# Criss-cross attention on 8 cores: the column stage in two halves of the columns, chunk by chunk

### What is the reference?

```python
q = einsum('nchw,oc->nohw', x, wq) + bq        # 64 channels
k = einsum('nchw,oc->nohw', x, wk) + bk        # 64 channels
v = einsum('nchw,oc->nohw', x, wv) + bv        # 512 channels
e_row = einsum('ncyx,ncyi->niyx', q, k)
e_col = einsum('ncyx,ncix->niyx', q, k)        # -1e30 where i == y
attn = softmax(concatenate([e_row, e_col], axis=1), axis=1)
a_row, a_col = attn[:, :96], attn[:, 96:]
out = einsum('niyx,ncyi->ncyx', a_row, v) + einsum('niyx,ncix->ncyx', a_col, v)
return gamma * out + x
```

### Which lines change?

The columns are taken in two halves of 12 blocks. In each half the order is chunk by chunk: 12 steps of chunk 0, 12 of chunk 1, and so on. The 12 weight blocks of a half are kept in `colw`, which has 14 slots (from 4), and the value tiles have 7 slots (from 11). Weight blocks are turned two steps ahead in the first pass of each half. The plane of a chunk is complete at the end of its pass in the second half and is stored there, in six requests (`OUT_RQ` 4, from 12).

```diff
-OUT_RQ = 12
+OUT_RQ = 4
-CS = 11
+CS = 7
-PAIR = CH * WIDE
+HB = NB // 2
 CE = 5
-CW = 4
+CW = HB + 2
+def column_step(t):
+    half, rest = divmod(t, CH * HB)
+    return rest // HB, half * HB + rest % HB
+def step_of(g, i):
+    return i // HB * CH * HB + g * HB + i % HB
+def turned_after(t):
+    g, i = column_step(t)
+    if g == 0 and i % HB + 2 < HB:
+        return i + 2
+    if g == CH - 1 and i < HB <= i + 2:
+        return i + 2
+    return None
...
-        colw = [at(f"colw{i}", [S, 2, BL], F16, COLW_AT + i * BLOCK) for i in range(CW)]
-        slots = [addr(t) for t in (wv_hi, wv_lo)] + [RING + k * COL_T for k in (5, 0, 1, 2, 3, 4, 6, 7, 8)]
+        weight_slots = [COLW_AT + i * BLOCK for i in range(4)] + [SPLIT + HALVES + i * BLOCK for i in range(8)]
+        weight_slots += [RING + 4 * COL_T + i * BLOCK for i in range(2)]
+        colw = [at(f"colw{i}", [S, 2, BL], F16, a) for i, a in enumerate(weight_slots)]
+        slots = [addr(t) for t in (wv_hi, wv_lo)] + [RING + k * COL_T for k in (5, 0, 1, 2, 3)]
...
             def load_col_tile(t):
-                j, g = divmod(t, CH)
+                g, i = column_step(WIDE * t)
                 if t >= CS:
                     sp.wait_ge(s_cavg, WIDE * (t - CS + 1))
                 sp.dma_start(col_tile[t % CS][:, :, :, :].rearrange("p l h c -> p l (h c)"),
-                             v_cols[g, :, j * WIDE * L:(j + 1) * WIDE * L, :]).then_inc(s_cin[t % CS], 16)
+                             v_cols[g, :, i * L:(i + WIDE) * L, :]).then_inc(s_cin[t % CS], 16)
...
                 if i + CE < NB:
                     act.dma_start(col_in[i % CE][:, :], col_exp_dram[:, i + CE, :]).then_inc(s_ein[i % CE], 16)
+                if i == 8:
+                    act.wait_ge(s_ravg, CH * NB)
                 if i >= CW:
-                    act.wait_ge(s_cavg, PAIR * ((i - CW) // WIDE + 1))
+                    act.wait_ge(s_cavg, step_of(CH - 1, i - CW) + 1)
...
             for g in range(CH):
-                act.wait_ge(s_ckept, STEPS - PAIR + WIDE * (g + 1))
+                act.wait_ge(s_ckept, step_of(g, NB - 1) + 1)
                 for i in range(NB // OUT_RQ):
                     act.dma_start(out_wide[g, i], planes[:, POS[g], i * OUT_RQ * BL:(i + 1) * OUT_RQ * BL])\
                         .then_inc(s_ost[g], 16)
...
-                if g < 2 and part and pair + 1 < NB // WIDE:
-                    col_weights_lo(WIDE * (pair + 1) + g)
+                if turned_after(t) is not None:
+                    col_weights_lo(turned_after(t))
...
-                if g < 2 and part == 0 and pair + 1 < NB // WIDE:
-                    turn_col_weights(WIDE * (pair + 1) + g)
+                if turned_after(t) is not None:
+                    turn_col_weights(turned_after(t))
```

More of the change, by code:

```diff
@@ L157, in criss_cross @@
         planes = sb("planes", [P, CH, PX], F32)
-        work = sb("work", [P, (TS * T_BYTES + 2 * HALVES + 2 * ROWW + (2 + CW + 3) * BLOCK) // 4], F32)
+        work = sb("work", [P, (TS * T_BYTES + 2 * HALVES + 2 * ROWW + (2 + 4 + 3) * BLOCK) // 4], F32)
         def addr(tensor):
@@ L170, in criss_cross @@
         COLW_AT = addr(work)
-        RING = COLW_AT + CW * BLOCK
+        RING = COLW_AT + 4 * BLOCK
         SPLIT = RING + TS * T_BYTES
@@ L221, in criss_cross @@
         col_in = [at(f"col_in{i}", [S, BL], F32, a) for i, a in enumerate(exp_slots)]
-        colw = [at(f"colw{i}", [S, 2, BL], F16, COLW_AT + i * BLOCK) for i in range(CW)]
         COL_T = WIDE * L * 2 * P * 2
-        slots = [addr(t) for t in (wv_hi, wv_lo)] + [RING + k * COL_T for k in (5, 0, 1, 2, 3, 4, 6, 7, 8)]
-        assert len(slots) == CS and RING + 9 * COL_T <= exp_slots[3]
+        weight_slots = [COLW_AT + i * BLOCK for i in range(4)] + [SPLIT + HALVES + i * BLOCK for i in range(8)]
+        weight_slots += [RING + 4 * COL_T + i * BLOCK for i in range(2)]
+        assert len(weight_slots) == CW and SPLIT + HALVES + 8 * BLOCK <= exp_slots[3]
+        colw = [at(f"colw{i}", [S, 2, BL], F16, a) for i, a in enumerate(weight_slots)]
+        slots = [addr(t) for t in (wv_hi, wv_lo)] + [RING + k * COL_T for k in (5, 0, 1, 2, 3)]
+        assert len(slots) == CS and RING + 6 * COL_T <= SPLIT + HALVES
         col_tile = [at(f"col_tile{i}", [S, WIDE * L, 2, P], F16, a) for i, a in enumerate(slots)]
@@ L1036, in _ @@
             for t in range(STEPS):
-                pair, g, part = t // PAIR, t % PAIR // WIDE, t % WIDE
-                j = WIDE * pair + part
+                g, j = column_step(t)
                 dve.wait_ge(s_cavg, t + 1)
@@ L1227, in _ @@
             for t in range(STEPS):
-                pair, g, part = t // PAIR, t % PAIR // WIDE, t % WIDE
-                j = WIDE * pair + part
+                (g, j), part = column_step(t), t % WIDE
                 if t >= CB:
```

### What did one profiled run look like?

How to read it: one execution, slowest core, us unless ns; L and a number is a source line. 1 busy time by engine, 2 the same in 40 slices (tenths; PEclk the granted TensorE clock), 3 DMA queues, 4 the chain that set the end, 5 groups by cost and what they waited for, 6 DMA issues and landing times.

```text
span 544.0 us, 10394 instructions; the slowest of 8 cores (534.5 to 544.0 us)
## 1 busy us (share of the span) xinstructions
PE 440.9 (81%) x3903; PEld 291.2 (54%) x3903; DVE 381.7 (70%) x690; ACT 261.8 (48%) x620; POOL 94.8 (17%) x138
## 2 busy tenths in 40 slices
PE   1679999999998999997899999999868787773000
PEld 0244544455544555453577777777867777773000
DVE  3888998999857888887477777776767676773000
ACT  2357767777775666663566566656631110210000
POOL 1012231222242222201011111111123212100000
PEclk9989999999999999999999999999999887988555
DMA  7447877787554788877598888878999999998998
GB/s 198 132 134 184 227 218 214 219 213 228 157 160 119 207 223 229 223 201 189 138 265 205 229 231 219 209 218 227 257 255 250 237 237 246 250 236 309 362 350 370
DMA packets 118658, 122.06 MB, mean 224 GB/s; under 512 B 6480, under 2 KB 112464, under 8 KB 117584
## 3 DMA queue, kind: packets, MB, share of 16 engines
q1 hardware_dynamic: 89664, 76.65, 51.9%
q10 hardware_dynamic: 28944, 44.75, 28.3%
HBM read 76.55 MB, written 44.83 MB: 223 GB/s over the span
## 4 chain that ended last, share of the span: by engine, by line
PE 60%; DMA 12%; DVE 9%; ACT 5%; issue 3%; ACTq 1%; SPq 0%; DVEq 0%
PE bank L1081 27%; PE pair L1202 12%; PE pair L1066 10%; DMA col_tile<-v_dram 9%; PE pair L1247 4%; PE pair L1100 3%; ACT col_exp L720 2%; DVE xl_mid L804 2%; DMA wv_in<-in_wvT 2%; PE pair L1177 2%; ACT xh_mid L611 1%; DMA v_tile<-v_dram 1%; DVE stats L943 1%; DVE planes L1041 1%; ACTq L596 1%
## 5 line engine op out<-in xcount | busy, mean ns | idle before, releaser
L1202 PE MATMUL pair<-roww,v_tile 128*128 128x192 f16 x864 | 75.4, 246 | 5.9 <-DMA v_tile<-v_dram 3.8
L1202 PEld LDWEIGHTS pair<-roww,v_tile 128*128 128x128 f16 x864 | 71.6, 98 | 11.2 <-DVE roww L1003 4.3
L817 DVE SCALAR_TENSOR_TENSOR v_tile<-bank,v_tile 128x512 f16<-128x512 f32 x72 | 49.2, 684 | 29.2 <-ACT v_tile L656 28.6
L1247 PE MATMUL pair<-colw,col_tile 96*128 96x96 f16 x960 | 55.0, 218 | 14.7 <-issue 10.5
L656 ACT ACTIVATE v_tile<-bank 128x512 f16<-128x512 f32 x72 | 42.5, 591 | 43.4 <-PE bank L1081 42.2
L1041 DVE SCALAR_TENSOR_TENSOR planes<-pair,u_col,planes 128x384 f32<-128x384 f32 x80 | 46.6, 610 | 20.6 <-PE pair L1247 20.2
L1016 DVE SCALAR_TENSOR_TENSOR planes<-pair,u_row,planes 128x384 f32<-128x384 f32 x96 | 55.5, 613 | 6.9 <-PE pair L1202 3.3
L1247 PEld LDWEIGHTS pair<-colw,col_tile 96*128 96x128 f16 x960 | 50.2, 105 | 17.2 <-issue 13.3
L629 ACT ACTIVATE planes<-planes,gbv 128x384 f32<-128x384 f32 x96 | 50.9, 604 | 0.0
L604 ACT ACTIVATE xh<-planes,sc_tab 128x1536 f16<-128x1536 f32 x24 | 37.8, 1576 | 25.2 <-DVE sc_tab L792 25.2
L797 DVE SCALAR_TENSOR_TENSOR xl<-planes,sc_tab,xh 128x768 f16<-128x768 f32 x48 | 46.6, 1010 | 0.7 <-ACT xh L604 0.7
(11 more groups left out here) (145 smaller groups left out, 854.8 us busy)
## 6 DMA issues: line engine op xcount, KB each, us to landing
v_dram<-v_tile SPq DMA_DIRECT2D x72, 256.0 KB, 3.9
col_tile<-v_dram SPq DMA_DIRECT2D x48, 384.0 KB, 17.2
out<-planes ACTq DMA_DIRECT2D x8, 2304.0 KB, 27.9
planes<-in_x ACTq DMA_DIRECT2D x40, 384.0 KB, 4.9
v_tile<-v_dram SPq DMA_DIRECT2D x52, 256.0 KB, 5.6
planes<-in_x SPq DMA_DIRECT2D x32, 384.0 KB, 5.2
x_mid<-in_x ACTq DMA_DIRECT2D x28, 256.0 KB, 4.8
row_exp_dram<-row_st SPq DMA_DIRECT2D x24, 144.0 KB, 4.1
```

Of the source, the lines that this page charges most:

```text
L817: dve.scalar_tensor_tensor(out=v_tile[tile_slot(q)][:, :, 1, :], in0=v_ps[q % 2].rearrange("p (g c) -> p g c", g=CH), scalar=1.0 / P_SCALE ...
L1202: last = pe.matmul(into[:, j * S:(j + 2) * S], v[:, g, half, :], roww[b % 2][:, a, 2 * j:2 * j + 2, :].rearrange("p s n -> p (s n)"), star ...
L1247: last = pe.matmul(c_ps[t % CB][:, r * S:(r + 1) * S], v[:, r, half, :], colw[j % CW][:, a, r * S:(r + 1) * S], start=i == 0, stop=i == 2)
```

### How long did it take before?

| | us |
|---|---|
| time, median of 3 runs | 544.62 |
| profiled execution, slowest core (core 1) | 544.0 span |
| spans of the 8 cores | 534.5 to 544.0 |
| TensorE busy | 440.9 (81%) |
| VectorE busy | 381.7 (70%) |
| ScalarE busy | 261.8 (48%) |
| GpSimd busy | 94.8 (17%) |
| DMA moved | 122.06 MB, mean 224 GB/s |
| mean granted TensorE clock, core 1 | 0.933 |

### What did the forecast say?

The prediction took the kernel to be bound by DMA where the change acts: 544.6 + 8 (idle DMA in first passes) - 3.4 (dip removed) - 1 (run size and mixing) = 548 us, range 537 to 557.

### Did it help?

New time over old: 1.0141, so slower.

The changed kernel takes 551.99 us (median of 4 runs, 551.46 to 553.72), against 544.62 us (median of 3 runs; a disturbed fourth took 598.29) for the kernel before. The ratio is 1.0141 with a 95% interval of 1.0111 to 1.0171: slower by about 7.7 us, or 7.4 by the medians. Some executions of these programs are disturbed by the chip, all cores of a die slowing together; the ratios leave them out, but a few medians include them.

A forecast was written before the change was run, and what follows sets the result against it.

The forecast's parts named there:

- the wait for reloads: First pass over a half: five col_in buffers, each reloaded only once turned; a reload lands 9.3 us later.
- the main term: First pass of each half: 4 us of idle DMA in each, 8 us together added to the time.
- The stage is bound by DMA: Column stage and output: loads and stores share 16 DMA engines, so storing earlier can only remove the 3.4 us dip.
- The dip ahead of the output: Between column loads and output stores: two 10 us stretches at DMA shares 0.88 and 0.82; removing them saves 3.4 us.
- The first pass takes about 22 us: First pass over a half: five blocks per 11 us make it about 22 us, where its tiles need 9.6 us of DMA.
- Seven tiles ahead hide most of the slow pass: First pass of each half: queued tiles cover about 11 us, leaving 4 us of idle DMA each, 8 us together.
- Fewer tiles in flight cost nothing by themselves: Value tile loads: they land in 16.7 us mostly by queueing, so fewer in flight add no time.
- Stores in runs of 6 KB instead of 18 KB, and mixed with loads: Output stores: shorter runs may cost a little, mixing may give a little back; 1 us of gain for both.
- The way to the other side: Output stores at 425 to 432 GB/s save 7 us and sooner col_in reloads halve starving: near 538 us; chance of faster 0.28.

### Why was the prediction right, and which of its terms were off?

The forecast was 548 us, slower, in a range of 537 to 557; the kernel took 551.99. The slow first pass that leaves the DMA engines idle is what the runs showed; the wait for reloads, by which the forecast explained it, is only a part of what makes the pass slow, and the main term was too small. With the measured sizes in its sum it would read 544.6 + 11.6 - 3.4 - 1.3 = 551.5 us.

The main cause of the slowdown is that the first pass of each half turns ten weight blocks in about as many steps, which takes so long that the DMA engines, which bound this stage, run out of free tile slots and idle for 11.6 us. With the first half put back to the order of pairs, and a block turned only every 2.4 steps, the kernel took 540.84 us, 11 us less than the changed kernel at the medians and 0.79% (0.53 to 1.06) less than the kernel before, with slots, request size and early stores as changed.

- **The stage is bound by DMA, so storing early can only fill gaps.** Right. In both kernels the DMA share was 1.00 to 1.05 from 400 us on wherever tiles were being loaded without a dip, and in the changed kernel 1.01 to 1.04 from 480 to 540 us.
- **The dip ahead of the output, 3.4 us, goes.** Right as a net term: from 480 us on there is no such dip. It hides a larger pair. With the stores alone held back to the last step the kernel took 560.55 us, 7 to 9 us more than the changed kernel, since loading chunk by chunk ends with a gap of 8 us before the first store would start.
- **The first pass takes about 22 us, on five buffers with a round of 11 us.** Right in time, and in part in its reason. Two rounds were measured at 12.6 and 11.0 us (the second: 9.14 landing, 0.83 weighing, 0.87 turning), and the results of the first twelve steps were added between about 406 and 429 us, those of the second half's between 455 and 478. But with no reload to wait for, the same passes of the changed kernel still took 17 us, so the reloads account for about 5 of the 22.
- **Seven tiles ahead hide most of the slow pass; 4 us of idle DMA in each half, 8 together.** This is the step that failed, in size. The idle was (0.30 + 0.16) x 10 = 4.6 us in the first half and (0.15 + 0.55) x 10 = 7.0 us in the second. With the second half's blocks turned earlier and nothing else moved, its dip went and the kernel took 544.67 and 545.65 us, 6 to 7 us less. The estimate priced the turning once a round and at no particular clock, while TensorE turns a block beside every step of the pass. Its granted clock was 0.50 (1.2 GHz) in the pass: after a stretch at 406 to 408 us in which it was busy for 0.16 us of 2, twelve matmuls took 0.96 us where they take 0.51 at 1.00, and turning a block 0.65 instead of 0.34. With the reloads left out, the changed kernel's first pass still left the share at 0.54 for 10 us, and its dips added up to 12 us, no less than with them; the kernel took 539.93 us, 12 us less, about what the 2.8 MB are worth. So waiting for reloads cannot be the whole cause. How the missing 3.6 us divide between the reload and the slow turning, no run separated.
- **Fewer tiles in flight cost nothing by themselves.** Right in the old order: the kernel before with 7 slots took 544.74 us, ratio 0.9998 (0.9969 to 1.0026), and tiles landed in 10.6 us. In the new order the slots set how long loading goes on during a slow pass, and there more of them could have hidden more; that was not tried.
- **Stores in runs of 6 KB instead of 18 KB, and mixed with loads: 1 us of gain for both.** About right for the two together. The queue rows of the DMA view show it (packets, MB, share of 16 engines); q1 carries the tiles, q10 the output and, in the kernel before until 476 us, the last weight block loads (1.3 of its 20.20 MB). First the kernel before from 440 to 544 us, where loads and stores follow each other, then the changed kernel from 480 to 530 us, where they mix:

```profile
q10 hardware_dynamic: 2169, 20.20, 54.5%
q1 hardware_dynamic: 3022, 10.59, 42.1%
```

```profile
q10 hardware_dynamic: 2225, 12.20, 73.7%
q1 hardware_dynamic: 1240, 4.35, 28.2%
```

Apart, q1 took 0.421 x 104 = 43.8 us of the engines for 10.59 MB, 242 GB/s, and q10 56.7 us for 20.20 MB, 356 GB/s. Mixed, the tiles went at 4.35 MB / 14.1 us = 309 GB/s and the stores at 12.20 MB / 36.9 us = 331. At the separate rates the mixed bytes would have taken 18.0 + 34.3 = 52.3 us, and they took 51.0. So mixing and the shorter runs together were worth about 1.3 us in these 50. No run changed the run size alone.

- **The way to the other side, 538 us: stores at 425 to 432 GB/s while other cores load, and reloads that land sooner.** It did not come. While tiles still loaded, the total was 293 to 378 GB/s in stretches of 10 us. Reloads did land sooner once the tile queue was dry (3.0 us at the least), but only after the idle time had begun. The Trainium skill, "DMA: Bandwidth & Descriptors", section "Where 436 GB/s comes from", puts HBM's limit for a core at about 358 GB/s and the fabric's at 435. The trace agrees with the first: the kernel before stored its output at 347 to 358 GB/s from 500 to 530 us. The 425 to 432 GB/s of single slices at its start and end lie below the second, but no run shows that the fabric set them.

### What carries over to other kernels?

Where DMA bounds a stage, a new order of work is worth what it does to the DMA share: list the dips that it removes and the dips that it makes, and price each as share missing times length. An order that reuses weights in long passes also bunches their preparation; count blocks per step in the busiest pass, not on average, against buffers per round trip, and check the turning itself at TensorE's lower clock. The remedy that worked here was an even rate (more buffers were not tried): prepare blocks through the stage ahead, and use the long passes only where the early stores need them.

### What did the runs show of the hardware?

- The same tile loads, 4 KB runs from rows 48 KB apart, took engine time at 242 GB/s with only small weight block loads beside them and at 309 GB/s beside stores, while the stores, also cut from 18 KB to 6 KB runs, went from 356 to 331 GB/s. A queue's share of the engines is thus no fixed price per byte; it depends on what runs beside it.
- TensorE's granted clock stayed at 0.50 from 408 to 430 us although the engine was busy for 8.4 and 8.9 us of 10 there, and was back at 0.91 over 430 to 440 us, where it was busy throughout. The Trainium skill, "TensorE: Matmul & The Clock Gate", section "What's actually happening", says that the lower clock is the default which activity lifts. The trace agrees in kind: the fall followed a stretch almost without matmuls, and the rise came with unbroken work.
- Taking 2.8 MB of loads out of a stage whose DMA share was 1.04 brought 6 us in the kernel before, instead of the 11.4 us that the bytes are worth, as the next limit, TensorE finishing behind the last tile, came up at once. In the changed kernel, whose early stores fill that gap, the same cut brought 12 us.
